# A two-layer decoder on one core: context keys before the norm, wide norms, and row selection by three 32-column matmuls

## The chip, the cores and the metric

One core of a Trainium2 chip runs the whole kernel. Its engines work side by side, each through its own queue in order: TensorE (PE, with its weight loads as PEld), VectorE (DVE), ScalarE (ACT), GpSimd (POOL) and SyncE (SP, which issues the DMAs). They wait for each other by semaphores. The metric is device time in microseconds (us) of one execution.

## The reference

The input x has 4 batches of 512 tokens with 128 features, the context has 154 tokens per batch. All attentions have 16 heads of 8 features. Cut to what matters:

```
x = LN(x + causal_linear_attention(x))              # "lin"
x = LN(x + softmax_attention(x, ctx))               # "cross 0", keys masked
x = LN(x + soft_mixture(x))                         # 8 experts of 64 slots, unit norm of x
x = LN(x + feature_attention(x))                    # exp features, 16 heads of 64
x = LN(x + softmax_attention(x, ctx))               # "cross 1", full mask
x = LN(x + sum over the best 2 of 4 experts of gate * encoder_layer(x))   # "expert 0", "expert 1"
return x
```

LN subtracts the mean over the features and divides by the square root of the variance plus 1e-5. The encoder layer is a softmax self-attention over 512 keys and a feed-forward net with a norm behind each.

## The kernel before

Two batches run at a time as two streams, s0 and s1, in two rounds. Each engine has one program per stream (`stream(w)`), written as a generator that yields before every step; `by_turns` (L326) merges the two programs of an engine by the strings in `ORDER_OF`, where each digit says how many steps of one stream are issued before the other's turn. That order is fixed when the kernel is built, and an engine never takes a later instruction first.

An attention has four head groups G of four heads. Its stages are named select, max, group 0 to 3 and tail.

- **Projections** (L780 keys, L782 queries, L785 values) write PSUM banks 1, 0 and 2. A context attention projects keys and values from `c_T`, the transposed context, padded to 160 keys. ACT adds the bias (L1316 keys, L1322 queries). DVE splits keys and queries into a high and a low half in f16 (L1501 the cast, L1502 the subtraction). DVE's `values` (L1512 to L1518) adds the bias of the values, three operations for a context attention.
- **Select** (`select_rows`, L839 and L840). For a head group, 96 rows are gathered in PSUM: high, low, high of the 32 rows of the group for keys, high, high, low for queries. Two matmuls with constant 0/1 tables of 128x96 do it, one accumulating on the other. Each attention has four key selects and four query selects, 2G and 2G+1 for group G.
- **Stacking** (`stack_rows`). ACT copies the query rows to `q_st` (L1331). For keys it writes four copies to `k_st`, each with the other three heads masked out (L1335, four operations per group; L1328 and DVE's L1556 for lin).
- **Max** (`max_step`): scores of 128 queries are put to PSUM (L850 for experts, L856 and L859 for context) and DVE reduces them to the negated maximum (L1567, L1571). In a context attention 14 such steps precede the first group. The maxima are transposed (L867) and copied into rows of `q_st` (L1588).
- **Groups**: the scores again, transposed (L888, L897), the exponential on ACT (L1345, L1352), the weighting (L948 context, L971 experts). In L897, L948 and L971 four matmuls with 32-column weights write the four 32-partition strips of one bank.
- **Tail**: the output rows are transposed (L979), normalised (L1610 to L1616), transposed (L758) and projected (L1048).

`take_bank` deals banks 0 to 2 in turn to selects, maximum steps, scores and so on, and waits until the former holder's data is read. Bank 3 is for outputs.

A norm (`layernorm`, L1673) runs on DVE: residual (L1769), statistics (L1667, L1670), variance plus epsilon (L1657, "var"); POOL raises it to the power -0.5 (L699); then four operations of 128x128, one per token tile, subtract the mean and multiply by the result (L1678). After that PE transposes x (`turn_x`, L758) and ACT copies it to `x_T` (L1309). The context attentions cross 0 and cross 1 follow norm 1 and norm 4, and all of their projections wait for that copy. The unit norm of the mixture works in the same way with four operations at L1805.

The DMAs of the start are issued by SP in one list; `load_b` counts six of them, among them the two tables `select` and `select_q`.

Of the kernel before, what the change touches and what calls it, by code (L numbers as in the profile page):

```python
# [26 lines left out]
H, DH = 16, 8  # L27
# [37 lines left out]
class Attention:  # L65
# [3 lines left out]
    def __init__(self, name, kind, before, nk, wq, wk, wv, wo, bq, bk, bv, scale):  # L69
        self.name, self.kind, self.nk, self.before = name, kind, nk, before  # L70
        self.self_keys = kind in ("causal", "self")
        self.has_max = kind != "causal"
        self.expert = self.nth = self.round = None
# [39 lines left out]
    def place_select(self, i):  # L113


        if not self.has_max:
            return at(f"{self.name} select", 0.2 + 0.1 * i)
        return at(f"{self.name} select", 0.4 + 0.3 * i) if i < 2 else at(f"{self.name} max", 0.1 * i - 0.15)

    def select_beside(self, G, tile):  # L120
        return [i for i, beside in self.late.items() if beside == (G, tile)]

# [141 lines left out]
def side_by_side(*programs):  # L264
# [3 lines left out]
    while due:  # L268
# [17 lines left out]
        "12222222222222225522222111122222222222"  # L286
    ),
    "tensor": (
        "c211112251111111111111113111113111111313141116112113111333213131116131111121111321111221111122112223"
        "211111311121232123132112211212231313131b11111121312141a411411111221111281212312111122211111112114111"  # L290
        "1211144311211123323122116222113233211111234111111111111122221111311123231311111112111122111313131317"
        "221511225211c111112351113212112223412331113142112113433322223111111222223132121111112123321112133211"
        "2115354211211111213113112332421111121172123311111111211233133321122421125221133222411111122313232111"
        "1211121311441111212142112111122211111131112122234121221111211221221114313211111121112312112113341221"
        "111111211233111121211112323321121222211211222112111121123211222313131316141111111211112e311291311111"
        "1121311111d11212121811211113131111111111221111111111233131313171213241213333334111133212111213111213"
        "13131f1311321221211241122211113111811222281211221111221231131111111111231131121112211261111111311125"
        "21211271521111213123112111222212222321111313321211121211131413141722171221211263c1211172213311311233"
        "2113322111114211211122112322311111122112114221122213311111112126211211111215342121122221214113121121"
        "1263211341122432234244211222211222111111112113332231211112222113322522111213134421251212333333333132"  # L300
        "2411221112312123332211311214111111121111211212122112142122121112243323343131111111241142112213112121"
        "12222114222141121122111214131911311149"
    ),
    "scalar": (
        "c212151415211141212123111212112111312121211111312212191312915119512111131811416312111112211141222111"
        "211142121714122132142121c111121111112111111122112111112222121112111121211222211221212121231111212312"
        "1112122122122111141121111222211152111131222111212122121112111212111112131112211121112111112111112131"
        "11113111211121111215121111111e3185311317412131211131111112211122426111121712141111332111115114111122"
        "1111351212111111121141311211112211111111411131211111131413161111113431112121a11211112111112112111111"
        "1111113313111212312122111111111121222111132132211311111111122211111211121122111211121122111121222111"  # L310
        "11231121212223121311121213111112111121122121111321221122411121111141211315194115"
    ),
    "vector": (
        "a211211111211111121112115125231213112522332131721121111121221211112211211111121321141514151121216134"
        "1a21713122123211122231315111212121111111211111111111121111122111121515151411112111411111119131121121"
        "4123132113121223111222211111123111113211121231123113112111111121111321133112211211211112111221222121"
        "2111211111112313221111111111111121132111112111111121121111435211222231111111122111221111121a16131113"
        "6131311181321111112153121214112413211113211111615131414242221134191514131114155121321913124171113113"
        "51211124513172113122212112121111131616161513112111522122b1312122212211121412111421111222111122111121"
        "2111121111111123211113212211113114212211111321111111222111111111122111212121112112121311121112131222"  # L320
        "12213212231121122122111111211111111221111211111111131112111122111111111111171211223147"
# [143 lines left out]
def build(nc, t):  # L465
    with ExitStack() as ctx:
# [20 lines left out]
        select = sb("select", [P, 2, NG, ST], F16)  # L487
        select_q = sb("select_q", [P, 2, NG, ST], F16)
# [84 lines left out]
        with nc.Block() as block:  # L573
# [6 lines left out]
            def _(sp):  # L580
# [16 lines left out]
                def load_first():  # L597
# [4 lines left out]
                    for dst, src in ((select[:, :, :, :], t["c16"][:, 2 * P:2 * P + 2 * NG * ST]),  # L602
                                     (select_q[:, :, :, :], t["c16"][:, 2 * P + 2 * NG * ST:]),
                                     (rows[:, 0:2, :], t["rows"][0:2].partition_broadcast(P)),
                                     (colmask[:, :], t["c32"][:, 2 * P:2 * P + GH]),
                                     (eye[:, :], t["c32"][:, 0:P]), (causal[:, :], t["c32"][:, P:2 * P])):
                        sp.dma_start(dst, src).then_inc(load_b, 16)
# [11 lines left out]
                    for dst, src in ((eye16[:, :], t["c16"][:, 0:P]), (w_a[:, 4:12, :], t["w_a"][:, 4:12, :]),  # L619
# [63 lines left out]
            def _(pool):  # L683
                def stream(w):
                    npow = [0]

                    def batch(it):
# [21 lines left out]
                        if it:  # L709
                            pool.wait_ge(w.x_done, 6 * it)  # L710
                        else:
                            pool.wait_ge(load_b, 16 * 6)
# [39 lines left out]
            def _(pe):  # L752
# [8 lines left out]
                def attention(w, a):  # L761
                    bank = w.bank
                    src = w.x_T if a.self_keys else w.c_T
                    if a.expert is None:
                        yield at(f"{a.name} select")
# [7 lines left out]
                        elif a.name == "cross 0":  # L773
                            if a.round == 0:
                                pe.wait_ge(load_c, 16 * 18)
                            pe.wait_ge(w.ctx_loaded, 16 * 5 * (a.round + 1))
                            pe.wait_ge(w.turned_out, turn_no(a.round, "x 1"))
                        else:
                            pe.wait_ge(w.turned_out, turn_no(a.round, "x 4"))
                        mm(bank[1][:, 0:a.nk], a.wk, src[:, 0:a.nk], start=True, stop=True).then_inc(w.projected, 1)  # L780
                        yield at(f"{a.name} select")
                        mm(bank[0], a.wq, w.x_T[:, :], start=True, stop=True).then_inc(w.projected, 1)  # L782
                        yield at(f"{a.name} select")
# [9 lines left out]
                    def take_bank(what, n):  # L793

                        k, before = a.bank_of(what, n), a.bank_before(what, n)
                        if before is not None:
# [9 lines left out]
                            elif held == "hidden":  # L806
                                pe.wait_ge(w.hidden_out, NT * ((TOPK + 1) * b.round + b.expert + 1) + m + 1)
                            else:
                                pe.wait_ge(held_until[held], b.past(counted[held]) + m + 1)
                        elif a.expert is None and k < 2:  # L810
                            pe.wait_ge(w.biased, a.past("biased") + 2)
# [1213 lines left out]
```

## Time and profile before

| | |
|---|---|
| median of 3 runs | 1352.89 us (1348.55 to 1353.49) |
| profiled execution | 1350.98 us, its span 1349.2 us |
| mean granted TensorE clock | 0.944 of full speed |
| instructions | 20097 |
| DMA | 20.80 MB, mean 15 GB/s |

The span goes from the first to the last instruction. Busy times overlap between engines, and matmuls are pipelined, so the end of one lies behind the start of the next. The chain of waits is followed back from the last instruction: at each step to what released it, or to the instruction before it on its engine.

### The profile page before, as it was taken

Reading aid. Unit: us, or ns where it says so; the run is one execution under the profiler, and the core shown is the slowest. Engines: PE = TensorE matmul, PEld = TensorE weight load, DVE = VectorE, ACT = ScalarE, POOL = GpSimd, SP = SyncE. Lnnn points to the kernel's source line nnn. Section 1 sums busy time; section 2 is a strip of 40 time slices with the busy share of each in tenths; the row PEclk is TensorE's granted clock in tenths of the full one; section 3 lists DMA queues with packets and bytes.
Section 4 is the critical chain, followed back from the end, with each engine's and each line's share of the span. In section 5 each row is a group of like instructions: output and inputs, shape, how many; then the busy total and the mean of one; then the engine's idle time right before and its main releaser. Section 6 shows DMA issues by size and latency. Waiting matters only on the chain.

```text
span 1349.2 us, 20097 instructions
## 1 busy us (share of the span) xinstructions
PE 1196.7 (89%) x7518; PEld 572.9 (42%) x7518; DVE 928.2 (69%) x2481; ACT 718.5 (53%) x1360; POOL 87.7 (6%) x85
## 2 busy tenths in 40 slices
PE   6979898889979999998878889989998899999895
PEld 3743355544432333443355435554543223343333
DVE  7887641557488788787488873455665887787946
ACT  2346334325457787766424544314444577877582
POOL 1010000100000000001111000010000000000002
PEclk9999998879979999999899999998898899999998
DMA  8000000000110000010101000000002000000100
GB/s 214 2 1 1 1 1 0 1 0 1 38 54 0 1 1 1 1 30 30 28 1 29 1 1 1 1 1 0 1 1 66 25 1 1 0 1 0 48 12 16
DMA packets 16088, 20.80 MB, mean 15 GB/s; under 512 B 4153, under 2 KB 11965, under 8 KB 15977
## 3 DMA queue, kind: packets, MB, share of 16 engines
q1 hardware_dynamic: 15993, 19.53, 5.1%
q8 instruction: 60, 0.98, 0.3%
q14 instruction: 35, 0.29, 0.1%
HBM read 18.45 MB, written 1.05 MB: 14 GB/s over the span
## 4 chain that ended last, share of the span: by engine, by line
PE 61%; DVE 25%; ACT 10%; issue 3%; DMA 1%; POOL 0%; SPq 0%; POOLq 0%; DVEq 0%; ACTq 0%
PE psum L888 7%; PE psum L971 7%; DVE neg_max L1567 6%; PE psum L850 5%; ACT k_st L1335 5%; PE psum L948 4%; PE psum L979 2%; PE psum L856 2%; DVE stats L1667 2%; PE psum L758 2%; ACT pt L1352 2%; PE psum L1061 2%; PE psum L1070 2%; PE psum L839 1%; PE psum L1268 1%
## 5 line engine op out<-in xcount | busy, mean ns | idle before, releaser
L1567 DVE TENSOR_REDUCE neg_max<-psum 128x1 f32<-128x512 f32 x512 | 326.8, 683 | 63.7 <-PE psum L850 60.8
L1352 ACT ACTIVATE pt<-psum 128x512 f32<-128x512 f32 x512 | 280.2, 608 | 118.7 <-PE psum L888 116.6
L888 PE MATMUL psum<-q_st,k_st 104*128 104x512 f16 (+1 forms) x640 | 229.9, 389 | 25.6 <-DVE neg_max L1567 11.5
L850 PE MATMUL psum<-k_st,q_st 96*128 96x512 f16 x512 | 188.0, 399 | 20.0 <-ACT k_st L1335 6.1
L1571 DVE TENSOR_REDUCE neg_max<-psum 128x2 f32<-128x320 f32 x256 | 115.9, 484 | 42.8 <-PE psum L859 31.3
L971 PE MATMUL psum<-pt,v 128*32 128x512 f32 x1024 | 139.6, 620 | 0.1
L1335 ACT ACTIVATE k_st<-psum,colmask 96x160 f16<-96x160 f32 (+1 forms) x256 | 116.7, 540 | 35.9 <-PE psum L840 35.2
L888 PEld LDWEIGHTS psum<-q_st,k_st 104*128 104x128 f16 (+1 forms) x640 | 61.8, 98 | 142.7 <-DVE neg_max L1567 53.7
L1345 ACT ACTIVATE pt<-psum 128x512 f32<-128x512 f32 x128 | 75.4, 604 | 86.6 <-PE psum L891 52.8
L699 POOL TENSOR_TENSOR rstd<-var,half 128x4 f32<-128x4 f32 x44 | 45.2, 1027 | 1051.9 <-DVE var L1657 1051.8
L850 PEld LDWEIGHTS psum<-k_st,q_st 96*128 96x128 f16 x512 | 48.8, 99 | 145.0 <-ACT pt L1352 34.5
L856 PE MATMUL psum<-k_st,q_st 105*128 105x320 f16 (+1 forms) x256 | 76.8, 316 | 8.2 <-DVE neg_max L1571 4.2
L1358 ACT COPY o_sb<-psum 128x512 f32<-128x512 f32 x80 | 47.0, 588 | 57.2 <-PE psum L933 34.5
L1331 ACT CAST q_st<-psum 96x512 f16<-96x512 f32 x80 | 47.2, 590 | 41.3 <-PE psum L840 40.9
L979 PE MATMUL psum<-eye,o_sb 128*128 128x128 f32 x320 | 51.5, 286 | 5.6 <-ACT o_sb L1358 5.1
L979 PEld LDWEIGHTS psum<-eye,o_sb 128*128 128x128 f32 x320 | 37.2, 145 | 31.4 <-issue 15.4
L1309 ACT COPY heads_T<-psum 128x512 f32<-128x512 f32 x36 | 21.1, 587 | 44.2 <-PE psum L758 44.1
L1596 DVE TENSOR_TENSOR pt<-psum,causal 128x512 f32<-128x512 f32 x64 | 41.7, 682 | 3.7 <-PE psum L883 3.6
L856 PEld LDWEIGHTS psum<-k_st,q_st 105*128 105x128 f16 (+1 forms) x256 | 25.0, 100 | 44.4 <-issue 14.7
L971 PEld LDWEIGHTS psum<-pt,v 128*32 128x32 f32 x1024 | 20.7, 109 | 50.0 <-issue 38.6
L839 PE MATMUL psum<-hid,select_q 128*96 128x512 f16 x80 | 32.9, 411 | 9.8 <-DVE pt L1546 5.2
L859 PE MATMUL psum<-bias_q,bigeye 128*128 128x320 f16 x128 | 40.3, 320 | 0.0
(254 smaller groups left out, 1863.0 us busy)
## 6 DMA issues: line engine op xcount, KB each, us to landing
ew<-in_ew SPq DMA_DIRECT2D x8, 578.0 KB, 4.7
er<-in_er SPq DMA_DIRECT2D x8, 384.0 KB, 4.8
ein<-in_ew SPq DMA_DIRECT2D x8, 193.0 KB, 2.4
x_T<-in_x_T SPq DMA_DIRECT2D x4, 256.0 KB, 3.0
x<-in_x SPq DMA_DIRECT2D x4, 256.0 KB, 3.6
out<-x SPq DMA_DIRECT2D x4, 256.0 KB, 2.4
pt<-in_wq_t SPq DMA_DIRECT2D x1, 512.0 KB, 4.4
pt<-in_wk_t SPq DMA_DIRECT2D x1, 512.0 KB, 5.2
```

The costliest lines, as they stand in the source:

```text
L850: mm(out[:, 0:a.nk], w.q_st[0:ST, G, qt * P:(qt + 1) * P], w.k_st[0:ST, G, g, 0:a.nk], start=True, stop=True).then_inc(w.max_scored, 1)
L856: last = mm(out, w.q_st[0:K, G, qt * P:(qt + 1) * P], w.k_st[0:K, G, g:g + 2, 0:SKP], start=True, stop=a.kind == "cross_key")
L888: last = mm(out, w.k_st[0:K, G, g, kt * P:(kt + 1) * P], w.q_st[0:K, G, :], start=True, stop=a.kind != "cross_full")
L948: last = mm(w.p[32 * g:32 * g + 32, 3, :], v[:, c:c + 32], w.hid[:, G % 2, :] if pt is None else pt[:, g, :], start=pt is not None, stop=p ...
L971: last = mm(w.p[32 * g:32 * g + 32, 3, :], w.v[:, kt, c:c + 32], w.pt[:, u % 2, g, :], start=kt == 0, stop=kt == a.units - 1, skip_group_c ...
L979: last = tr(bank[k][:, qt * P:(qt + 1) * P], w.o_sb[:, G % 2, qt * P:(qt + 1) * P], eye[:, :])
L1331: copy(w.q_st[0:ST, G, :], w.bank[a.bank_of("select", i)][0:ST, :]).then_inc(w.stacked, 1)
L1335: last = actv(w.k_st[0:ST, G, g, 0:a.nk], w.bank[a.bank_of("select", i)][0:ST, 0:a.nk], ACT.Identity, scale=colmask[0:ST, g:g + 1])
L1345: actv(w.pt[:, G % 2, tile, :] if tile < GH else w.hid[:, G % 2, :], w.bank[a.bank_of("score", G * a.tiles + tile)], ACT.Exp).then_inc(w.w ...
L1352: actv(w.pt[:, u % 2, g, :], bank, ACT.Exp).then_inc(w.weighted, 1)
L1567: V.tensor_reduce(w.neg_max[:, G, qt, g:g + 1], w.bank[a.bank_of("max", n)][:, 0:a.nk], AX.X, ALU.max, negate=True).then_inc(w.reduced, 1)
L1571: V.tensor_reduce(w.neg_max[:, G, qt, g:g + 2], w.bank[a.bank_of("max", n)][:, 0:2 * SKP].rearrange("p (j k) -> p j k", j=2), AX.X, ALU.ma ...
```

## The change

1. **Select.** The tables go. A select is three matmuls whose weights are 32 columns of the f16 identity `eye16`, each writing its own 32-partition strip of the bank.
2. **Norms.** `layernorm` subtracts the mean in one 128x512 operation while POOL computes the power, and multiplies by the power in another. The unit norm is changed alike. What stands beside POOL's power is now a step of its own in the order.
3. **Context keys.** For cross 0 and cross 1 the projection of keys and values, the key bias, the split of the keys, the values, the four key selects and their stacking are issued in the stage of the norm before. The split and the values stand beside POOL's power, behind the centring. The transposing of x, which writes bank 0, is issued behind the key selects, and waits until all four groups of keys are stacked. The query projection follows it.
4. **Order.** The strings of `ORDER_OF` for PE, ACT, DVE and POOL are new, and `load_b` counts five DMAs (`eye16` among them), `load_c` one fewer.

```diff
     def select_rows(i):
-        n, hi, lo, sel = (a.nk, w.k_hi, w.k_lo, select) if keys else (S, w.q_hi, w.q_lo, select_q)
-        out = bank[take_bank("select", i)][0:ST, 0:n]
-        mm(out, sel[:, 0, G, :], hi[:, 0:n], start=True, stop=False)
-        mm(out, sel[:, 1, G, :], lo[:, 0:n], start=False, stop=True).then_inc(w.selected, 1)
+        n, halves = (a.nk, (w.k_hi, w.k_lo, w.k_hi)) if keys else (S, (w.q_hi, w.q_hi, w.q_lo))
+        k = take_bank("select", i)
+        for part, half in enumerate(halves):
+            last = mm(w.p[32 * part:32 * part + 32, k, 0:n], eye16[:, 32 * G:32 * G + 32], half[:, 0:n],
+                      start=True, stop=True, skip_group_check=True)
+        last.then_inc(w.selected, 1)
...
+        if a.context and i % 2 == 0:
+            return at(self.norm, 0.55 + 0.03 * i)
...
     for where, what, n in a.start():
+        if a.context and (what, n) == ("select", 1):
+            yield from turn_x(w, a.round, between, a.past("stacked") + NG)
+            yield at(f"{a.name} select", 0.2)
+            pe.wait_ge(w.turned_out, turn_no(a.round, f"x {between}"))
+            mm(bank[0], a.wq, w.x_T[:, :], start=True, stop=True).then_inc(w.projected, 1)
...
-    def turn_x(w, it, n):
+    def turn_x(w, it, n, stacked=0):
         yield at(f"norm {n}", 0.8)
+        if stacked:
+            pe.wait_ge(w.stacked, stacked)
         pe.wait_ge(w.x_done, 6 * it + n)
         turn(w, w.bank[0], w.x)
...
+    if a.context:
+        for G in range(NG):
+            yield a.place_select(2 * G)
+            stack_rows(2 * G)
+        yield at(a.norm, 0.85)
+        take(w, a.round, w.x_T[:, :], w.bank[0], f"x {between}")
...
-    def layernorm(w, npow, phase, dst):
+    def layernorm(w, npow, phase, dst, beside=None):
         statistics(w)
-        yield from rsqrt(w, npow, phase, w.mv[:, :, 1], LN_EPS)
-        for i in range(NT):
-            last = V.tensor_scalar(dst[:, i, 0:D], w.r[:, i, :], w.mv[:, i, 0:1],
-                                   w.rstd[:, (npow[0] - 1) % NORMS, i:i + 1], ALU.subtract, ALU.mult)
-        return last
+        wide = lambda a: a.unsqueeze(2).to_broadcast([P, NT, D])
+        def centre():
+            link(V.tensor_tensor(w.r[:, :, :], w.r[:, :, :], wide(w.mv[:, :, 0]), ALU.subtract))
+            if beside is not None:
+                beside()
+        yield from rsqrt(w, npow, phase, w.mv[:, :, 1], LN_EPS, then=centre)
+        return V.tensor_tensor(dst[:, :, 0:D], w.r[:, :, :], wide(w.rstd[:, (npow[0] - 1) % NORMS, :]), ALU.mult)
...
+        def new_x(phase, next_one=None):
+            def context():
+                split(w, next_one, 0)
+                values(w, next_one)
+            last = yield from layernorm(w, npow, phase, w.x, context if next_one else None)
```

## Rows read from the trace of the kernel before

**Rows 1.** The page: busy time, share of the span and instructions of each engine.
```profile
PE 1196.7 (89%) x7518; PEld 572.9 (42%) x7518; DVE 928.2 (69%) x2481; ACT 718.5 (53%) x1360; POOL 87.7 (6%) x85
```
**Rows 2.** The page: the chain of waits, by engine and by line.
```profile
PE 61%; DVE 25%; ACT 10%; issue 3%; DMA 1%; POOL 0%; SPq 0%; POOLq 0%; DVEq 0%; ACTq 0%
PE psum L888 7%; PE psum L971 7%; DVE neg_max L1567 6%; PE psum L850 5%; ACT k_st L1335 5%; PE psum L948 4%; PE psum L979 2%; PE psum L856 2%; DVE stats L1667 2%; PE psum L758 2%; ACT pt L1352 2%; PE psum L1061 2%; PE psum L1070 2%; PE psum L839 1%; PE psum L1268 1%
```
**Rows 3.** Chain by line in 67 to 115, 255 to 345, 720 to 825, 905 to 1025 us.
```profile
by line: DVE neg_max L1571 12.4%; ACT k_st L1335 10.1%; DVE pt L1596 6.7%; PE psum L856 5.3%; PE psum L782 5.2%; issue 4.5%; DVE x L1678 4.1%; ACT pt L1345 4.0%; PE psum L929 3.9%; PE psum L948 3.9%; PE psum L933 2.8%; PE psum L758 2.8%; DV
by line: PE psum L856 10.4%; PE psum L948 10.3%; PE psum L859 9.0%; PE psum L1268 7.8%; PE psum L1274 5.8%; PE psum L888 5.5%; PE psum L891 5.4%; PE psum L1251 4.0%; PE psum L1244 4.0%; DVE o_sb L1856 3.7%; PE psum L839 2.3%; DVE x L1678 2.
by line: PE psum L948 12.3%; DVE neg_max L1571 6.6%; PE psum L856 5.3%; PE psum L758 4.4%; PE psum L979 4.1%; PE psum L888 3.8%; PE psum L1169 3.5%; PE psum L1160 3.5%; ACT k_st L1335 3.3%; PE psum L1187 3.0%; PE psum L1048 2.9%; PE psum L8
by line: PE psum L948 10.8%; PE psum L856 7.7%; PE psum L859 6.5%; PE psum L888 5.8%; PE psum L1268 5.5%; PE psum L891 5.1%; PE psum L1234 4.5%; PE psum L1274 3.8%; PE psum L979 3.2%; PE psum L1244 3.0%; PE psum L1251 3.0%; DVE o_sb L1856 2
```
**Rows 4.** PE in order of time: start, us, line, shape, count [idle before].
```profile
103.71 0.42 PE L839 MATMUL psum<-hid,select_q 128*96 128x512 f16 x1
103.96 0.38 PE L840 MATMUL psum<-hid,select_q 128*96 128x512 f16 x1
104.27 0.40 PE L897 MATMUL psum<-q_st,k_st 105*32 105x512 f16 x4
104.60 0.45 PE L856 MATMUL psum<-k_st,q_st 105*128 105x320 f16 x2
...
406.20 0.42 PE L839 MATMUL psum<-hid,select 128*96 128x512 f16 x1
406.45 0.38 PE L840 MATMUL psum<-hid,select 128*96 128x512 f16 x1
406.68 0.39 PE L888 MATMUL psum<-q_st,k_st 104*128 104x512 f16 x1
406.91 0.38 PE L850 MATMUL psum<-k_st,q_st 96*128 96x512 f16 x1
407.22 1.07 PE L971 MATMUL psum<-pt,v 128*32 128x512 f32 x8
```
**Rows 5.** PE by line and form: count | busy us, mean ns | idle before.
```profile
L839 PE MATMUL psum<-hid,select_q 128*96 128x512 f16 x80 | 32.9, 411 | 9.8 <-DVE pt L1546 5.2 <-DVE hid L1502 2.1 <-ACT k_st L1335 1.6
L839 PE MATMUL psum<-hid,select 128*96 128x512 f16 x48 | 19.2, 401 | 2.5 <-issue 1.5 <-DVE hid L1502 0.7 <-DVE neg_max L1567 0.4
L839 PE MATMUL psum<-hid,select 128*96 128x160 f16 x32 | 7.8, 244 | 0.0
```
**Rows 6.** POOL and DVE in order of time, in a norm 1.
```profile
89.70 1.02 POOL L699 TENSOR_TENSOR rstd<-var,half 128x4 f32<-128x4 f32 x1 [18.29 <-DVE var L1657]
90.95 1.11 DVE L1678 TENSOR_SCALAR x<-r,mv,rstd 128x128 f32<-128x128 f32 x4
```
**Rows 7.** DVE and ACT by line and form: count | busy us, mean ns.
```profile
L1801 DVE TENSOR_TENSOR r<-x 128x512 f32<-128x512 f32 x4 | 2.8, 689 | 0.1
L1501 DVE CAST hid<-hid 128x160 f16<-128x160 f32 x8 | 1.9, 240 | 9.1 <-ACT hid L1316 9.1
L1502 DVE TENSOR_TENSOR hid<-hid 128x160 f16<-128x160 f32 x8 | 2.6, 326 | 0.3
L1512 DVE TENSOR_TENSOR v<-psum,rows 128x128 f32<-128x128 f32 x8 | 2.3, 282 | 1.3 <-PE psum L785 1.3
L1335 ACT ACTIVATE k_st<-psum,colmask 96x160 f16<-96x160 f32 x128 | 39.5, 389 | 22.5 <-PE psum L840 22.2
```
**Rows 8.** The chain piece by piece, 86 to 104 us: start, us, what.
```profile
89.45 0.17 DVE var L1657
...
93.94 0.53 PE psum L780 x2
...
97.57 1.23 ACT k_st L1335 x4
...
99.81 0.31 PE psum L856
...
100.30 1.24 ACT k_st L1335 x4
```

More of the change, by code:

```diff
@@ L72, in __init__ @@
         self.has_max = kind != "causal"
+        self.context = kind.startswith("cross")
+        self.norm = {"cross 0": "norm 1", "cross 1": "norm 4"}.get(name)
         self.expert = self.nth = self.round = None
@@ L293 @@
[L293 to L297, printed above, removed]
@@ L1337, in stack_rows @@
                         last.then_inc(w.stacked, 1)
+                    k_bank, q_bank = (1, 0) if a.expert is None else [a.bank_of("project", i) for i in range(2)]
+                    yield at(a.norm, 0.1) if a.context else at(f"{a.name} select", 0.05 if a.expert else 0)
+                    act.wait_ge(w.projected, a.past("projected") + 1)
+                    actv(w.k_full[:, 0:a.nk], w.bank[k_bank][:, 0:a.nk], ACT.Identity, bias=a.bk,
+                         scale=a.k_scale).then_inc(w.biased, 1)
+                    if a.context:
+                        for G in range(NG):
[3 more added lines that the diff above has]
+                        take(w, a.round, w.x_T[:, :], w.bank[0], f"x {between}")
+                    yield at(f"{a.name} select", 0.15 if a.expert else 0)
+                    act.wait_ge(w.projected, a.past("projected") + (3 if a.context else 2))
+                    if a.expert is not None:
+                        act.wait_ge(w.e_bias, a.nth + 1)
+                    actv(w.q_full, w.bank[q_bank], ACT.Identity, bias=a.bq, scale=a.scale).then_inc(w.biased, 1)
                     def weights(G, tile):
@@ L1360, in attention @@
                     for i in range(2 * NG):
-                        if i not in a.late:
+                        if i not in a.late and not (a.context and i % 2 == 0):
                             yield a.place_select(i)
@@ L1417, in batch @@
                         yield from attention(w, lin)
-                        yield at("norm 1", 0.8)
-                        take(w, it, w.x_T[:, :], w.bank[0], "x 1")
-                        yield from attention(w, cross0)
+                        yield from attention(w, cross0, 1)
                         yield at("unit norm", 0.8)
@@ L1463, in batch @@
                         take(w, it, w.kx_T[:, :], w.bank[2], "kx")
-                        yield at("norm 4", 0.8)
-                        take(w, it, w.x_T[:, :], w.bank[0], "x 4")
-                        yield from attention(w, cross1)
+                        yield from attention(w, cross1, 4)
                         yield at("norm 5", 0.8)
@@ L1524, in attention @@
-                    if a.value_tile is None:
+                        split(w, a, i)
+                    if a.value_tile is None and not a.context:
                         yield at(f"{a.name} select", 0.2)
-                        values()
+                        values(w, a)
                     if a.expert == 0:
```

212 lines of the change are left out of this document (98 added, 114 removed).

## The prediction

> **What bounds the kernel now.** I read the page first. TensorE (PE) is busy 89% of the span, VectorE (DVE) 69%, ScalarE (ACT) 53% [rows 1]. The chain of waits is 61% PE, 25% DVE, 10% ACT, and its largest lines are the score and weighting matmuls, the reductions of L1567 and the key stacking L1335 [rows 2]. So there is no single bound: two streams hand work to each other, PE carries most of the chain, and a microsecond saved on one engine comes back only where that engine ends the wait.
>
> Then I read the chain by line in the four stretches that hold the eight context attentions, cross 0 and cross 1 of two streams in two rounds. The key stacking is 10.1% of the first stretch and 3.3% of the third, and is not among the dozen largest lines of the other two [rows 3]. That is 0.101 x 48 = 4.8 us and 0.033 x 105 = 3.5 us, and in the other two less than the last share that is read there, 2.3% x 90 = 2.1 us and 3.0% x 120 = 3.6 us. Between 8.3 and 14.0 us of the chain are thus the stacking of context keys, with expert keys not in these stretches.
>
> **The three-matmul select.** Before, a select is two matmuls of 512 columns, one after the other on the full-width array. The rows show them starting 0.25 apart and the next matmul 0.23 later (406.20, 406.45, 406.68), so a select holds PE for 0.48 us, or 0.46 at the closest spacing [rows 4]. After, it is three matmuls with 32-column weights into three column groups. The nearest operation is L897, four such f16 matmuls of 512 columns: together they take 0.40 us, so they run side by side. But entering and leaving costs time: L840 to L897 is 0.31, where wide follows wide at 0.23, and from L897 to the next wide matmul is 0.33. With the f32 group L971 it is the same: 0.31 from L850 into it [rows 4]. A select after therefore holds PE for 0.08 + 0.33 = 0.41 us.
>
> The Trainium skill states this price as a rule ("TensorEngine Tiling (Array Packing)", section Key Properties): changing the tiling mode drains the TensorE. By that rule too the pack gains little between wide matmuls, and the 0.31 and 0.33 of rows 4 agree.
>
> There are 80 query selects and 48 key selects of 512 columns, and 32 key selects of 160 (L839 has 160 in all) [rows 5]. The 128 wide ones save 0.05 to 0.07 each: -6 to -9 us of PE time. The 32 narrow ones cost: two matmuls of 160/512 x 0.23 = 0.07 take 0.14 before; a pack takes 0.08 + 0.33 - 0.16 = 0.25: +3.5 us. PE in sum: -2.5 to -5.5 us, some back-to-back packs sharing one change of mode. What does improve is the delay until the rows can be stacked: 0.25 + 0.38 = 0.63 from the first start to the last end before [rows 4], 0.40 to 0.48 after: -0.15 to -0.23. L839 is 1% of the chain, so 7 to 20 us [rows 2], and I put its twin L840 at the same: 14 to 40 us, or 30 to 87 selects at 0.46. If all were waited for by the stacking, -20 us; if all were followed in the chain by another matmul, nothing; with an exposed change of 0.1 at every one of 160, +16 us. I take 60 selects, half of them waited for, 0.17 each: **-5 us**.
>
> **The wide norms.** Before, four L1678 follow the power on POOL and take 1.11 us [rows 6]; after, one 128x512 product. The like of it, L1801, takes 0.689 [rows 7]. The centring, another 0.69, lies beside the power, which takes 1.02 us plus hand-offs: 89.45 to 90.95 from var to the first L1678 is 1.50 [rows 6, 8]. So each norm is 0.42 us shorter. The unit norm changes in the same way, at the same price. A stream has eight norms without context work and two unit norms: 4.2 us; half passes through to the end, since the other stream fills the rest: **-2 us** (ends: 0 and -4). DVE gets more to do: 2 x 0.69 - 1.11 = 0.27 for 28 groups, 7.5 us; it is hidden under the power unless the other stream's reductions stand behind it. DVE is 25% of the chain: **+2 us** (ends 0 and +7.5).
>
> **Context keys early.** Moved ahead of x are: K and V projection, key bias, split, values, and all 16 stackings of a context attention. What that removes behind x: the K projection, 0.53 on the chain [rows 8], and the stackings during the maximum steps. What it adds: three of the four groups' banks are used for selects and the fourth select takes bank 0 again, so the turn of x waits until all four groups are stacked. On PE everything of the other stream queued behind that turn waits too.
>
> Worked out from var at 0: hand-off 0.25 (89.45 to 89.70), centring 0.69, cast 0.24, subtraction 0.33, pack 0.40, four stackings of 4 x 0.309 (39.5 / 128) = 1.23: 4.9; sum 6.8, with hand-offs 7.0 us [rows 4, 6 to 8]. x itself is written at 0.25 + 0.69 + 0.57 + 3 x 0.28 (values) + 0.69 = 3.0, before at 92.06 - 89.45 = 2.6. POOL's residual that waits for x is not needed before the next norm and hides the 0.4. But the fourth stacking, at 7.0, is what is late next. The turn starts 4.4 us later than before; less 0.53 and a select's 0.17 the first maximum step starts 3.7 us later, where it now starts 10.4 us after var (99.81 against 89.45) [rows 8].
>
> Eight contexts at 3.7 are 30 us if the chain passes through all of them, and 0 if the other stream fills PE in every one. PE is idle only 11% [rows 1], so there is work to fill with: half, +15. Against it the stackings leave the maximum steps: -8 to -14 of the chain, but there the 14 reductions of DVE that precede the first group are late next, so I take -10. Together **+5 us** (ends -14 and +22).
>
> **Loads and order.** Two tables of 192 KB no longer load and eye16 moves up. Nothing in the rows waits for the tables: 0. The written-out interleaving of the two streams is dealt anew on four engines. No row prices that: an order that gains or pays one wait like the 3.7 above in each of a stream's four contexts moves the end by 15 us either way; I take 0.
>
> **Sum:** -5 - 2 + 2 + 5 = 0 on the profiled 1350.98 us (span 1349.2 and 1.8 around it). The median of the three runs is 1.9 above that. I forecast 1352.5 us.
>
> **Rivals.**
> Faster, the waits are filled: the early work falls into PE's idle time in both streams, the chain loses its 10 us of stackings, the selects give 5 to 10, the norms 4: 1352.9 - 17 = 1336. For it: the norm stage leaves ACT and PE of that stream idle. Against: the turn waits for ACT, not for x.
>
> Faster, the pack has no price: three matmuls for little more than one. Three in sequence at 0.23 over 0.40 less the 0.15 of a matmul's tail (0.38 - 0.23) save 0.46 - 0.25 = 0.21 on 128 selects, 27 us of PE, at PE's 61% of the chain -16: 1337. The Trainium skill has a rule for it ("TensorE: Matmul & The Clock Gate", section Measured speedup vs the span model): three column tiles gave 2.38x. By that figure the pack would be 0.69 / 2.38 = 0.29 us, an estimate. Against it stand the 0.31 and 0.33 [rows 4].
>
> Slower, the turn behind the fourth stacking: ACT also serves the other stream. Stackings of one stream follow each other by 2.7 us when that happens (97.57, 100.30) [rows 8]; four at that pace put the turn 6 us later still, 9.7 for a context. Four contexts of one stream: +39, less the 14 of stackings and 5 of selects and norms: +20, 1373. It decides as soon as the fourth stacking ends after x, and it wins over the filling where the other stream also waits for ACT.
>
> Slower, the groups don't run side by side: 3 x 0.23 against 0.46 on 128 selects, +29, at 61% +18: 1371. L897's 0.40 for four is against it.
>
> **How the numbers follow.** Forecast 0.34; waits filled 0.27; pack without price 0.07; turn behind the stacking 0.30; not side by side 0.02. About 0.5% (7 us) is what a measurement can tell from no change. Faster 0.34, same 0.34, slower 0.32. The likeliest's own range is 1346 to 1360. With both rivals' sides and the bound on the order the range is 1331 to 1375.
>
> **What would show it.** In the changed profile: the three select matmuls start within some ns and the next wide matmul about 0.33 later (right), or at 0.22 (wrong: no price). The last operation of a norm is one product of 0.69. In norms 1 and 4 the turn of x starts about 7 us after var and the transposes wait for L1335's successor (right); if it waits for x, the stacking is hidden and the forecast too high. From var to the first maximum step 14 us instead of 10.4. L1335's successor leaves the maximum steps. I am wrong if the time leaves 1346 to 1360, above all if the order moves waits that none of these rows has.

## The result, and the profile after

| | before | after |
|---|---|---|
| median of the runs side by side | 1352.12 us (1348.55 to 1353.49) | 1329.33 us (1324.48 to 1330.29) |
| profiled span | 1349.2 us | 1328.2 us |
| mean granted TensorE clock | 0.944 | 0.936 |

After to before is 0.983 (95% interval 0.981 to 0.986): 22.8 us faster, 1.7 us below the low end of my range. I had forecast no change.

The page of the changed kernel: busy time of each engine, and the chain of waits by engine and by line.
```profile
PE 1179.6 (89%) x7678; PEld 552.2 (42%) x7678; DVE 930.3 (70%) x2425; ACT 713.8 (54%) x1356; POOL 91.0 (7%) x85
...
PE 60%; DVE 26%; ACT 9%; issue 4%; POOL 0%; DMA 0%; POOLq 0%; DVEq 0%; ACTq 0%
PE psum L895 8%; PE psum L978 7%; DVE neg_max L1584 6%; PE psum L857 6%; ACT k_st L1336 5%; PE psum L955 5%; PE psum L863 2%; PE psum L986 2%; DVE neg_max L1588 2%; PE psum L1082 2%; ACT pt L1370 2%; PE psum L762 2%; DVE stats L1685 2%; PE psum L1287 2%; DVE pt L1613 1%
```
Against [rows 1, 2] hardly a share has moved; PE has 160 matmuls more and is busy 17 us less. A page of shares can't say where 21 us of span went. What can is a milestone that both kernels pass: POOL's power in each norm (L699 before, L703 after), 22 per stream. The time between two of them, read in both traces, is the length of a stage of one stream. Here are those of the stretch from the unit norm to norm 4 in round 0, first before, then after (start, length, line).
```profile
169.51 1.01 POOL L699 TENSOR_TENSOR rstd<-var,half 128x4 f32<-128x4 f32 x1 [2.88 <-DVE var L1657]
...
243.20 1.02 POOL L699 TENSOR_TENSOR rstd<-var,half 128x4 f32<-128x4 f32 x1 [41.79 <-DVE var L1657]
...
295.62 1.02 POOL L699 TENSOR_TENSOR rstd<-var,half 128x4 f32<-128x4 f32 x1 [34.42 <-DVE var L1657]
```
```profile
173.93 1.38 POOL L703 TENSOR_TENSOR rstd<-var,half 128x4 f32<-128x4 f32 x1 [2.53 <-DVE var L1674]
...
237.33 1.02 POOL L703 TENSOR_TENSOR rstd<-var,half 128x4 f32<-128x4 f32 x1 [33.08 <-DVE var L1674]
...
282.07 1.02 POOL L703 TENSOR_TENSOR rstd<-var,half 128x4 f32<-128x4 f32 x1 [22.38 <-DVE var L1674]
```
These three are stream 1's unit norm, norm 3 and norm 4 (the rows left out are stream 0's). 243.20 - 169.51 = 73.7 us became 63.4, and 52.4 became 44.7. Seven of the stages, read in the same way, with the runs e5 to e8 that are told below:

| stage, us | before | after | e5 | e6 | e7 | e8 |
|---|---|---|---|---|---|---|
| cross 0, s1 round 0 (norm 1 to norm 2) | 75.9 | 81.9 | 75.9 | 82.1 | 77.6 | 82.6 |
| mixture, s1 round 0 (unit norm to norm 3) | 73.7 | 63.4 | 73.7 | 63.4 | 64.3 | 71.6 |
| features, s1 round 0 (norm 3 to norm 4) | 52.4 | 44.7 | 52.4 | 44.9 | 60.3 | 55.7 |
| cross 1, s0 round 0 (norm 4 to norm 5) | 94.8 | 97.7 | 94.8 | 97.8 | 102.3 | 109.4 |
| cross 1, s1 round 0 | 77.8 | 85.8 | 77.9 | 85.9 | 79.4 | 85.5 |
| cross 1, s0 round 1 | 102.2 | 94.4 | 99.4 | 94.1 | 102.5 | 94.1 |
| last experts (s0's norm 5, round 1, to the end) | 340.3 | 326.8 | 332.1 | 338.3 | 340.3 | 329.8 |

Of the eight stages that hold the context edit seven became longer, by 1.0 to 8.0 us; cross 1 of stream 0 in round 1 became 7.8 us shorter. The others that became shorter in the table hold neither context keys nor anything else of the change that is as large: mixture, linear features, experts. The time of a stage is not that of its own work alone, since the other stream's steps run beside it.

### The profile page after: what moved, and what is told of

The parts are those of the page before. It is cut to its first block, busy times and chain, and to the rows that moved or that the text cites. A ratio compares the mean times of both kernels' runs of the same rounds, so it can differ in the third digit from the quotient of the medians.

```text
span 1328.2 us, 20391 instructions
## 1 busy us (share of the span) xinstructions
PE 1179.6 (89%) x7678; PEld 552.2 (42%) x7678; DVE 930.3 (70%) x2425; ACT 713.8 (54%) x1356; POOL 91.0 (7%) x85
## 3 DMA queue, kind: packets, MB, share of 16 engines
q8 instruction: 62, 1.02, 0.3%
## 4 chain that ended last, share of the span: by engine, by line
PE 60%; DVE 26%; ACT 9%; issue 4%; POOL 0%; DMA 0%; POOLq 0%; DVEq 0%; ACTq 0%
PE psum L895 8%; PE psum L978 7%; DVE neg_max L1584 6%; PE psum L857 6%; ACT k_st L1336 5%; PE psum L955 5%; PE psum L863 2%; PE psum L986 2%; DVE neg_max L1588 2%; PE psum L1082 2%; ACT pt L1370 2%; PE psum L762 2%; DVE stats L1685 2%; PE psum L1287 2%; DVE pt L1613 1%
## 5 line engine op out<-in xcount | busy, mean ns | idle before, releaser
L1584 DVE TENSOR_REDUCE neg_max<-psum 128x1 f32<-128x512 f32 x512 | 326.3, 684 | 64.3 <-PE psum L857 61.6
L1370 ACT ACTIVATE pt<-psum 128x512 f32<-128x512 f32 x512 | 281.7, 607 | 105.2 <-PE psum L895 102.3
L857 PE MATMUL psum<-k_st,q_st 96*128 96x512 f16 x512 | 184.6, 399 | 16.4 <-DVE neg_max L1584 6.1
L978 PE MATMUL psum<-pt,v 128*32 128x512 f32 x1024 | 134.4, 603 | 0.1
L703 POOL TENSOR_TENSOR rstd<-var,half 128x4 f32<-128x4 f32 x44 | 49.0, 1114 | 1020.7 <-DVE var L1674 1020.7
L845 PE MATMUL psum<-hid,eye 128*32 128x512 f16 (+1 forms) x480 | 58.9, 384 | 20.8 <-DVE hid L1514 10.6
L1839 DVE TENSOR_REDUCE nmax<-psum 128x1 f32<-128x512 f32 x32 | 22.1, 692 | 30.4 <-PE psum L1182 18.2
L845 PEld LDWEIGHTS psum<-hid,eye 128*32 128x32 f16 x480 | 15.2, 95 | 65.4 <-issue 22.2
```

The lines of the kernel that those rows point to most:

```text
L845: last = mm(w.p[32 * part:32 * part + 32, k, 0:n], eye16[:, 32 * G:32 * G + 32], half[:, 0:n], start=True, stop=True, skip_group_check=True)
L857: mm(out[:, 0:a.nk], w.q_st[0:ST, G, qt * P:(qt + 1) * P], w.k_st[0:ST, G, g, 0:a.nk], start=True, stop=True).then_inc(w.max_scored, 1)
L978: last = mm(w.p[32 * g:32 * g + 32, 3, :], w.v[:, kt, c:c + 32], w.pt[:, u % 2, g, :], start=kt == 0, stop=kt == a.units - 1, skip_group_c ...
L1370: actv(w.pt[:, u % 2, g, :], bank, ACT.Exp).then_inc(w.weighted, 1)
L1584: V.tensor_reduce(w.neg_max[:, G, qt, g:g + 1], w.bank[a.bank_of("max", n)][:, 0:a.nk], AX.X, ALU.max, negate=True).then_inc(w.reduced, 1)
```

## The experiments

**One edit at a time, the order held fixed (e1 to e4).** Two runs make one edit in the kernel before, with its own order; two take one edit back out of the changed kernel, with its own order.

e1, the select:
```diff
-    mm(out, sel[:, 0, G, :], hi[:, 0:n], start=True, stop=False)
-    mm(out, sel[:, 1, G, :], lo[:, 0:n], start=False, stop=True).then_inc(w.selected, 1)
+    for part, half in enumerate(halves):
+        last = mm(w.p[32 * part:32 * part + 32, k, 0:n], eye16[:, 32 * G:32 * G + 32], half[:, 0:n], ...)
+    last.then_inc(w.selected, 1)
```


> The kernel before, with its own order, and only the select changed: three 32-column matmuls instead of two with the tables, which no longer load. If the pack brings the 22 us (theory: its price in changes of tiling mode is hidden or too small): 1330 to 1335. If the new order brings them (rival: the pack is neutral, as 0.41 against 0.46 to 0.48 us of the rows says): 1345 to 1352, that is 0 to -7 for the shorter delay before the stacking.

e2, the norms:
```diff
-    for i in range(NT):
-        last = V.tensor_scalar(dst[:, i, 0:D], w.r[:, i, :], w.mv[:, i, 0:1], ..., ALU.subtract, ALU.mult)
+    yield from rsqrt(..., then=centre)     # w.r minus its mean, 128x512, behind var
+    return V.tensor_tensor(dst[:, :, 0:D], w.r[:, :, :], wide(w.rstd[...]), ALU.mult)
```


> The kernel before, with its own order, and only the norms and the unit norm made wide, the centring issued right behind var. If the norms bring the gain: 1330 to 1340. If they are worth what the sum of the prediction gave (0.42 us on 10 norms of a stream, half of it passing through, and more work for VectorE): 1348 to 1354.

e3, the lines of e1 in the other direction, in the changed kernel:

> The kernel after, with its order, and only the select set back to two matmuls with the tables. If the pack brings the gain: about 1350. If order and context keys bring it: 1330 to 1337. The order was dealt for the short select, so some of a loss here can be a misfit.

e4, the lines of e2 in the other direction, in the changed kernel:

> The kernel after, with its order, and only the norms and the unit norm set back to four narrow operations each behind the power; the context work stays beside the power, without the centring in front. If the norms bring the gain: 1342 or more. If they are worth 2 to 5 us: 1331 to 1335. If the centring in front of the keys' split costs more than the narrow tail: below 1329.

Measured: e1 1348.95 us (to before 0.998, interval 0.996 to 1.000); e2 1363.85 (1.008, 1.005 to 1.011); e3 1330.77 (0.984, 0.980 to 0.988); e4 1330.03 (0.985, 0.982 to 0.988). So the pack is worth 3 us with the order of before (its interval reaches 1.000) and 1.4 us in the changed kernel; the wide norms cost 12 us with the order of before and save 0.7 in the changed kernel. The 1.4 and the 0.7 can't be told from nothing: the four runs of the changed kernel lie 5.8 us apart. e2 is a miss, and e4 lies between two of the ranges that were expected. None of it is 22 us; what is left is the context edit and the order.

**Half of one order in the other kernel (e5 to e8).** The lists of `ORDER_OF` are spliced: within one stage the steps of both streams follow one another as in the other kernel, outside it as in the kernel's own. No other line changes. In e5 to e7 no step had to be moved beyond that; in e8 four had to be, so that no engine waits for a step that stands behind the waiting one.

e5, from place 966 of PE's list on (455 of ACT's, 548 of DVE's):
```diff
 "tensor": "...
-22171221211263c121117221331131...
+381111122112611121a34231323212...
```


> The code of the kernel before, word for word; only its written-out order is changed, and only for the steps of the last expert stage (from norm 5 of round 1 to the end): there the two streams' steps follow one another on each engine as in the changed kernel. The code of that stage is the same in both kernels, and the streams enter it equally far apart in both traces (25.4 us before, 24.9 us after), but from stream 0's norm 5 to the end it takes 340.3 us before and 326.7 us after. Theory A (the deal of the steps itself is what pays): the stage shortens by about 13 us here too, 1335 to 1344 us. Theory B (the stage is shorter because of what the context edit hands to it): 1348 to 1356 us, no change.

e6, the same stage the other way round, in the changed kernel:

> The changed kernel with the order of the kernel before in the last expert stage alone. Theory A (the deal pays): 1337 to 1346 us, it loses the 13 us again. Theory B (what reaches the stage pays): 1326 to 1333 us.

e7, from place 141 of PE's list on, until its last steps of round 0's norm 4:
```diff
 "tensor": "...
-1111121312141a4114111112211112...
+221214121419212112111432112171...
```


> The code of the kernel before, and its order but for the steps from the unit norm to norm 4 of round 0 (mixture and linear features), which follow one another as in the changed kernel (42 places of the lists differ in each direction). Stream 1 takes 126.1 us for that stretch before and 108.1 us after, stream 0 114.8 and 105.5. Theory A (the deal pays): stream 1's stretch falls by 10 to 18 us, and the end by 5 to 15: 1337 to 1347 us. Theory B (the stretch is shorter for what lies around it, the other stream's context stage above all): 1348 us or more.

e8, the same stretch the other way round, in the changed kernel:

> The changed kernel with the order of the kernel before from the unit norm to norm 4 of round 0. Theory A: it loses 5 to 15 us, 1334 to 1344 us. Theory B: 1326 to 1333 us.

Measured: e5 1344.05 us (0.995, 0.993 to 0.997), e6 1341.24 (0.993, 0.990 to 0.995), e7 1350.67 (1.000, 0.998 to 1.002), e8 1352.06 (1.000, 0.998 to 1.001). By medians e5 wins 7.5 us of 22, e6 gives back 11.9, e8 gives back all. In the table the last stage follows the list that it was given, not the code: 340.3 goes to 332.1 in e5, 326.8 to 338.3 in e6. Theory A holds there, short of its 13 us in both: the stage moves by 8.2 us in e5 and by 11.5 in e6.

e7 came out in the range of theory B, with 124.6 us for stream 1's stretch where theory A wanted 10 to 18 less than 126.1, and e8 lost more than theory A said. The mixture of stream 1 falls from 73.7 to 64.3 us as it was dealt, and then the next two stages give it back: 52.4 to 60.3, and stream 0's cross 1 94.8 to 102.3. The traced run of e7 was its longest, 1360.22 us, but what made it so lies partly ahead of the spliced steps (stream 1's norm 1 comes at 94.37 us, before at 89.70), and from stream 0's unit norm to its norm 5 it takes 209.3 us, before 209.5. A deal fits what stands around it; a piece of a better one is not a better piece. So e7 and e8 don't say what that stretch's deal is worth by itself, only that a misfit there costs up to 23 us.

The rows of the last stage show what the list changes. One row for each kernel: the stretch, its length, busy us of PE (count), PEld, DVE, ACT, POOL, then the granted clock, DMA share and GB/s; in order before, after, e5, e6.
```profile
1008.90:1349.20 340.30, 302.10 (x1620) 117.71 (x1620) 249.74 (x616) 217.86 (x405) 22.02 (x20) 0.95 0.06 17
```
```profile
1001.40:1328.20 326.80, 289.74 (x1652) 111.83 (x1652) 250.80 (x608) 218.16 (x405) 22.30 (x20) 0.96 0.06 18
```
```profile
1008.20:1340.30 332.10, 294.89 (x1620) 116.36 (x1620) 249.60 (x616) 218.38 (x405) 22.10 (x20) 0.96 0.06 17
```
```profile
998.60:1336.90 338.30, 298.94 (x1652) 112.60 (x1652) 251.38 (x608) 217.99 (x405) 22.93 (x20) 0.95 0.06 17
```
PE isn't waiting less: its idle time is 38.2, 37.1, 37.2 and 39.4 us. Its matmuls, the same 1652 in after and e6, are busy 9.2 us less in after. The same stage cut into five stretches, each counted from its own start, shows some of the reason (last column but two: the clock; first after, then e6; the first stretch, at 0.85 in both, is left out).
```profile
1040.00:1060.00 20.00, 15.57 (x72) 5.50 (x70) 17.08 (x34) 14.07 (x25) 1.18 (x1) 0.94 0.09 30
1060.00:1260.00 200.00, 190.11 (x1092) 68.23 (x1092) 167.77 (x362) 152.47 (x283) 6.78 (x6) 1.00 0.03 9
1260.00:1317.00 57.00, 52.37 (x320) 23.71 (x319) 35.20 (x121) 35.74 (x66) 8.70 (x8) 1.00 0.02 8
1317.00:1328.20 11.20, 0.00 (x0) 0.00 (x0) 7.12 (x30) 0.00 (x0) 2.42 (x2) 0.58 0.16 47
```
```profile
1037.20:1057.20 20.00, 16.45 (x66) 5.84 (x65) 14.95 (x27) 13.57 (x24) 1.18 (x1) 0.78 0.08 14
1057.20:1257.20 200.00, 188.31 (x1060) 65.80 (x1058) 165.15 (x358) 148.25 (x275) 7.71 (x7) 1.00 0.03 9
1257.20:1314.20 57.00, 52.24 (x316) 21.08 (x316) 31.96 (x95) 36.99 (x69) 5.00 (x6) 0.97 0.03 8
1314.20:1336.90 22.70, 9.42 (x42) 5.67 (x40) 15.42 (x63) 3.34 (x5) 5.55 (x5) 0.76 0.08 24
```
After the same 316 us PE is through in after, and has 42 matmuls to go in e6. At the two levels of 2.4 and 1.2 GHz a clock of 0.78 over 20 us is 0.22 / 0.5 x 20 = 8.8 us at half speed, where after has 2.4; in the next stretch but one it is 3.4 against none. Taken matmul by matmul, PE works 26.1 us at half clock in e6 and 12.7 in after, 27.1 before and 19.1 in e5. Half of 13.4 is 6.7 of the 11.5 us between e6 and after; 2.3 are idle time, 2.5 I can't place. That is worked out from rows. No run here sets the clock. Over the whole span PE works 130 us at half clock before and 134 after, so the sum doesn't tell these two apart; but the runs below show that this sum holds two changes that pull opposite ways, the order and the select.

**A new deal for the code of before (e9 to e12).** The lists are dealt anew by a search: steps of one stream move past steps of the other on any engine, and a move is kept, with few exceptions, when a replay of the steps with durations of the trace ends earlier. Nothing but `ORDER_OF` differs from the kernel before (e9, e10) or the changed one (e11, e12), some 2,200 places in the five lists.
```diff
 "tensor": "
-c211112251111111111111113111113...
+321111427111213121124262312212...
```


> The code of the kernel before, word for word, with its written-out order dealt anew by a search of mine (steps of one stream moved past steps of the other, on every engine, kept when a replay of the steps with durations from the trace ends earlier). The same search with the same effort is given to the changed kernel's code beside it. Theory A (the gain is the deal, and the code before could have had it): 1329 us or less. Theory B (early context keys make room that no order of the code before has): over 1340 us. If the durations of the trace don't carry over to another order: 1352 us or more, and the run tells nothing.

> As the run above, from another start of the search, to see how far two deals of the same code lie apart. Theory A: 1329 us or less, within 10 us of the other. Theory B: over 1340 us.

> The changed kernel's code, dealt anew by the same search. Theory A (the deal is the gain): within 10 us of the code before dealt anew. Theory B (the context edit is the gain): at least 10 us below it. By either, if the durations carry over, below 1329 us, and then faster than both kernels.

> As the run above, from another start of the search. Theory A: within 10 us of the two deals of the code before. Theory B: at least 10 us below them.

Measured: e9 1328.69 us (0.984, 0.981 to 0.988), e10 1336.95 (0.987, 0.980 to 0.993), e11 1338.92 (0.992, 0.990 to 0.995), e12 1343.11 (0.994, 0.993 to 0.996). The code of before, without one of the change's edits, reaches the time of the changed kernel. Theory B, over 1340, is out for e9; e10's runs all lie below 1340, but its interval reaches 1341. e10 is some us short of theory A's mark, and that is the second reading: two deals of one code, from one search, lie 8 us apart, and three of before lie between 1328.7 and 1352. For the changed code the durations carried over badly: the search left it 10 to 14 us above its own order, so "below 1329" was wrong. That e11 and e12 lie at least 10 us below the code of before (theory B) is out as well; theory A's "within 10 us" holds beside e10 and fails beside e9, which lies 10.2 and 14.4 us lower.

By the working above, the clock has a large part in what an order is worth. In e9 PE works 102 us at half clock, 28 less than before, most of that in the last stage (27 to 7 us); half of 28 is 14 of the 23 us of span that e9 gains. In e10 code and order are the same in every run, and three runs that were granted a clock of 0.941 took 1336.5 to 1338.6 us where one that was granted 0.956 took 1322.8.

**The same deal for late and early context keys (e13 to e15).** e13 and e14 both have the pack and narrow norms and differ in the context edit; each has a deal from one search, which now also counted stretches at half clock. e15 is e9 with e1's edit.
```diff
 e15, beside e9:
-    mm(out, sel[:, 0, G, :], hi[:, 0:n], start=True, stop=False)
-    mm(out, sel[:, 1, G, :], lo[:, 0:n], start=False, stop=True).then_inc(w.selected, 1)
+    for part, half in enumerate(halves):
+        last = mm(w.p[32 * part:32 * part + 32, k, 0:n], eye16[:, 32 * G:32 * G + 32], half[:, 0:n], ...)
```


> The code of the kernel before with the three-matmul select, dealt anew by a search that also counts a stretch at half clock behind each gap of TensorE; it starts from the deal of e9. Context keys are late, norms narrow. Theory A (the deal is all): 1315 to 1330 us. If the clock in the search is worth something, below e15.

> The same as e13 and by the same search (it starts from the deal of e11), but with early context keys: the changed kernel with narrow norms. Theory A (early context keys bring nothing by themselves): at or above e13, by up to 10 us. Theory B (they bring something): below e13 by 5 us or more.

> The deal of e9 as it stands, with the three-matmul select in place of the two tables. The select alone was worth 3 us with the order of before (e1) and 1.4 us in the changed kernel (e3): 1325 to 1328 us here, against 1328.7 for e9. Above 1332 the select costs in this deal.

Measured: e13 1341.46 us (0.992, 0.990 to 0.995), e14 1341.99 (0.993, 0.990 to 0.996), e15 1337.09 (0.989, 0.983 to 0.994). e13 and e15 missed their ranges. With the context edit and without it the time is the same to half a microsecond, with some 3 us of uncertainty: early context keys bring nothing that these deals show. But each code has one deal here, and two deals of one code lay 8 us apart above; an effect of some us, either way, could hide in that. Counting the clock in the search helped nothing, e13 lies above e15. And the select that saves 3 us in one order adds 8 in the deal of e9: no overlap of the single runs (1335.6 to 1338.1 against 1326.2 to 1333.6), though the intervals overlap. No run beats the changed kernel by more than the measurement tells.

The clock tells more than the times. Two pairs differ in the select alone, and the three-matmul select comes second in each: e9 and e15, then e3 and the changed kernel.
```profile
core 0: 1326.0 us, clock 0.952
```
```profile
core 0: 1334.5 us, clock 0.934
```
```profile
core 0: 1329.7 us, clock 0.950
```
```profile
core 0: 1328.2 us, clock 0.936
```
PE works 102 us at half clock in e9 and 141 in e15, 104 in e3 and 134 in the changed kernel. Half of the difference is 19 and 15 us. The clocks of the single runs don't overlap either: 0.943 to 0.952 against 0.932 to 0.935, and 0.949 to 0.954 against 0.936 to 0.940. The kernel before and e1 differ in the same direction, less clearly (0.939 to 0.947 against 0.928 to 0.940). So the packed select goes with a lower clock in all three orders, and wins most or all of that back elsewhere, since the times differ by less. Where it does, and why PE falls to half clock more often beside it, no run shows.

## Why the prediction was wrong, step by step

**The step that failed** is "Loads and order", where I wrote of the new order: "No row prices that: an order that gains or pays one wait like the 3.7 above in each of a stream's four contexts moves the end by 15 us either way; I take 0." The runs leave it nearly the whole result. A new deal alone moves the code of before by 22 us (e9) or 14 (e10), and one stage's deal alone by 7.5 to 12 (e5, e6). In the changed kernel itself 12 of the 22.8 us are shown to be the order's, by e6; for the rest it is argued from e9, e13 and e14, as no run has the context edit with the order of before. My bound was also built on the wrong place: waits in the context stages. The deal paid in mixture and experts, where the diff changes little else. And the bound was too small: 15 us below 1352.5 is 1337.5, and e9 lies at 1328.7. The range's low end of 1331 follows from none of the terms as they stand, for the rival's 1336 less the bound is 1321. The prediction's last sentence did name an order that moves other waits as the likeliest way to be wrong, and it gave the faster side 0.34; but both of its faster rivals had other reasons, so that they pointed the right way is luck.

**The select** was right in kind. I put it at 0.41 us on PE. In e1 it stands between wide matmuls (start, length, line):
```profile
417.69 0.39 PE L848 MATMUL psum<-k_st,q_st 96*128 96x512 f16 x1
418.01 0.40 PE L836 MATMUL psum<-hid,eye 128*32 128x512 f16 x3
418.36 0.39 PE L848 MATMUL psum<-k_st,q_st 96*128 96x512 f16 x1
418.58 0.38 PE L886 MATMUL psum<-q_st,k_st 104*128 104x512 f16 x1
```
The three run side by side, 0.40 us for all, and the way from one L848 to the next is 0.67 where wide follows wide at 0.22: 0.45 us. The two matmuls of before cost 0.46 to 0.48 [rows 4]. Over all places where one wide select stands between wide matmuls at full clock without a pause, the median is 0.42 in e1 (33 places) and 0.43 before (36). So the change of mode takes nearly all of what the pack saves on PE, and the rival "the pack has no price" is out; -5 was predicted, -3.2 (e1) and -1.4 (e3, within the noise) measured. What it does to the clock (e15) was no term of the sum.

**The wide norms** were put at -2 and +2. In the changed order the sum is -0.7 (e4, within the noise), in the order of before +12 (e2): the term depends on the deal, and I had no row for why. In e2 the centring follows var at once:
```profile
95.09 0.17 DVE L1657 TENSOR_SCALAR var<-mv 128x4 f32<-128x4 f32 x1
95.17 0.68 DVE L1679 TENSOR_TENSOR r<-r,mv 128x512 f32<-128x512 f32 x1
95.34 1.39 POOL L699 TENSOR_TENSOR rstd<-var,half 128x4 f32<-128x4 f32 x1 [19.81 <-DVE var L1657]
...
96.92 0.48 DVE L1571 TENSOR_REDUCE neg_max<-psum 128x2 f32<-128x320 f32 x1
97.33 0.68 DVE L1682 TENSOR_TENSOR x<-r,rstd 128x512 f32<-128x512 f32 x1
```
POOL's power takes 1.39 us, where it took 1.02 [rows 6]. Of the 0.42 that I gave each norm 0.05 is left, and the product here also waits behind a reduction of the other stream. The centring and the longer power are the same in all 28 wide norms of e2. What the other 0.27 us of DVE per norm and the reductions behind the centring add up to, to reach 12, no run splits.

**Context keys early.** The mechanism was right, its place in the end was not. Norm 1 of stream 1 in the changed kernel, in order of time:
```profile
87.84 0.17 DVE L1674 TENSOR_SCALAR var<-mv 128x4 f32<-128x4 f32 x1
87.92 0.48 DVE L1588 TENSOR_REDUCE neg_max<-psum 128x2 f32<-128x320 f32 x1
88.09 1.02 POOL L703 TENSOR_TENSOR rstd<-var,half 128x4 f32<-128x4 f32 x1 [13.44 <-DVE var L1674]
88.32 0.68 DVE L1697 TENSOR_TENSOR r<-r,mv 128x512 f32<-128x512 f32 x1
...
89.99 2.36 ACT L1336 ACTIVATE k_st<-psum,colmask 96x160 f16<-96x160 f32 x8 [2.13 <-PE psum L845]
...
91.47 0.68 DVE L1702 TENSOR_TENSOR x<-r,rstd 128x512 f32<-128x512 f32 x1
...
92.22 0.61 ACT L1332 CAST q_st<-psum 96x512 f16<-96x512 f32 x1
...
92.68 2.40 ACT L1336 ACTIVATE k_st<-psum,colmask 96x160 f16<-96x160 f32 x8
...
95.93 1.06 PE L762 MATMUL psum<-eye,x 128*128 128x128 f32 x4
...
103.53 0.71 PE L863 MATMUL psum<-k_st,q_st 105*128 105x320 f16 x4
```
x is done 4.3 us after var starts, the stackings end at 7.2 (95.08), with a cast for the other stream among them, and the turn of x follows at 8.1; I had put it at 7.0, behind the fourth stacking. The first maximum step of this stream comes 15.7 us after var, 14 was predicted, 10.4 it was [rows 8]. So the stage did get longer, 6.0 and 8.0 us for stream 1 in round 0 (table). The part "I take -10" for stackings that leave the maximum steps failed: in the windows of [rows 3] the chain by line is now
```profile
by line: DVE neg_max L1588 22.5%; ACT k_st L1336 9.3%; PE psum L863 6.3%; PE psum L994 6.0%; issue 5.1%; PE psum L955 3.9%; DVE stats L1685 3.7%; DVE q_st L1605 3.6%; PE psum L762 3.1%; DVE hid L1514 2.8%; DVE r L1697 2.7%; DVE r L1791 2.5%
by line: PE psum L955 12.1%; PE psum L863 9.8%; PE psum L866 7.8%; PE psum L895 6.4%; PE psum L1287 6.1%; PE psum L898 5.8%; ACT k_st L1336 5.1%; DVE neg_max L1588 4.8%; PE psum L1257 4.3%; PE psum L1264 3.8%; DVE o_sb L1882 3.7%; DVE pt L1
by line: PE psum L955 13.9%; PE psum L863 8.1%; DVE neg_max L1588 7.5%; PE psum L986 5.5%; PE psum L895 4.8%; issue 4.5%; ACT k_st L1336 4.3%; PE psum L762 3.6%; PE psum L1182 3.5%; PE psum L1173 3.5%; PE psum L1060 3.1%; PE psum L994 2.6%;
by line: PE psum L955 12.2%; PE psum L863 8.3%; PE psum L866 7.0%; PE psum L895 6.2%; PE psum L898 5.5%; PE psum L1281 5.0%; PE psum L1287 4.8%; PE psum L1257 3.4%; ACT k_st L1336 3.0%; PE psum L1264 2.9%; PE psum L1251 2.9%; DVE o_sb L1882
```
The stacking has 9.3% of 48, 5.1% of 90, 4.3% of 105 and 3.0% of 120 us: 4.5, 4.6, 4.5 and 3.6, in sum 17.2 us, where before it had between 8.3 and 14.0. That the longer stage costs the end nothing that e13 and e14 show fits what the rival "the waits are filled" said of PE: while one stream is late, the other's steps run. Its time, 1336, came from gains that weren't there.

What stays open: which single change of place in the lists makes the mixture 10 us shorter, why PE falls to half clock less often in the last stage of the new deal, and why it does so more often beside the three-matmul select.

## What to carry to other kernels

Where a diff contains a hand-dealt order of two interleaved streams, the order is a term of its own, and its bound is not a few waits: deals of one code lay 23 us apart here, 1.7% of the span. Give the old code a new deal before crediting any edit. Edits of a few microseconds can be judged only with the order held fixed, and then only for that order: the same select came out at -3, -1 (within the noise) and +8 us. Compare two kernels stage by stage at a milestone that both pass; the shares of the page hardly moved. And compare their granted clocks: between kernels of nearly the same time the time at half clock differed by 30 us.

## What the hardware showed unexpectedly

A 128x512 operation of two SBUF tensors on VectorE lengthens a small GpSimd operation that starts behind it. In e2, 28 of 28 centrings start 0.17 us ahead of POOL's power, and the power takes 1.38 us or more; in the changed kernel it does so in the 10 of 28 norms where the centring starts first, and takes 1.01 to 1.04 in the 14 where another step of DVE lies between and the centring starts while the power runs. The centring takes 0.68 to 0.70 in both cases. An operation of the same size that reads PSUM and SBUF (pt<-psum,causal, 0.69, again 0.17 us ahead) leaves the power of 728.00 at 1.02. The product that waits for the power bears its length out: it starts 1.48 us after the power of 826.27, with VectorE idle for 0.97 before it, and 1.14 us after that of 800.20. A step that was harmless by its own length was so made harmless, or not, by the order.

The Trainium skill ("SBUF — State Buffer", section "SBUF: two separate sides") has a rule for it: VectorE with two SBUF inputs and GpSimd share one pair of ports, and whichever starts first holds it for the whole instruction. Where VectorE is first the rows agree in kind: POOL is 0.36 us longer. Where POOL is first they do not: by the rule the centring that starts at 88.32 beside the power of 88.09 to 89.11 would end late, and it ends after its usual 0.68.
